# Which of the scan's waits VectorE's scan instruction carries itself

### What does this kernel compute?

```python
def step(h, inp):
    u_t, d_t, b_t, c_t = inp
    dA = jnp.exp(d_t[..., None] * A)
    dBu = (d_t * u_t)[..., None] * b_t[:, None, :]
    h = dA * h + dBu
    y = jnp.einsum('bdn,bn->bd', h, c_t)
    return (h, y)
```

### Which lines change?

The three waits that are always needed before a scan come in another order. As built, the scan carries the wait for dBu (`B_started`) itself in the loop, and the waits for first columns and decays stand in the separate wait instruction ahead of it. The work is the same.

```diff
             def scan(q, b, c, h):
                 m = 2 * (NB * CI * q + CI * b + c) + h
                 at_least(dve, sem("B_summed"), m - 3)
+                dve.wait_ge(sem("B_started"), m + 1)
                 dve.wait_ge(sem("B_carried"), m + 1)
                 dve.wait_ge(sem("B_decays"), m + 1)
-                dve.wait_ge(sem("B_started"), m + 1)
 
                 dve.tensor_tensor_scan(hb[(2 * c + h) % 4], dA[h], banks[:, 0:HN * TC], 0.0, ALU.mult, ALU.add)\
```

### What did one profiled run look like?

How to read it: one execution, slowest core, us unless ns; L and a number is a source line. 1 busy time by engine, 2 the same in 40 slices (tenths; PEclk the granted TensorE clock), 3 DMA queues, 4 the chain that set the end, 5 groups by cost and what they waited for, 6 DMA issues and landing times.

```text
span 6652.9 us, 84042 instructions
## 1 busy us (share of the span) xinstructions
PE 5246.4 (79%) x27178; PEld 4256.9 (64%) x27178; DVE 4796.0 (72%) x3417; ACT 3986.1 (60%) x8794; POOL 3866.1 (58%) x2095
## 2 busy tenths in 40 slices
PE   7999966676766676776667676765399999999999
PEld 5777745555555555555555555553298898898888
DVE  6666649999999999999999999996823323332332
ACT  3444447888888888888888888884033333332332
POOL 1111129999999999999999999994111111111111
PEclk9999976677777777777777777776699999999999
DMA  2333342222322222222222222222012222221220
GB/s 94 102 102 98 100 107 55 66 75 68 73 65 75 65 76 67 76 67 76 67 72 70 73 70 70 71 65 75 3 22 78 68 47 54 71 76 25 72 72 7
DMA packets 385320, 454.82 MB, mean 68 GB/s; under 512 B 30387, under 2 KB 312115, under 8 KB 384530
## 3 DMA queue, kind: packets, MB, share of 16 engines
q1 hardware_dynamic: 364946, 414.84, 22.0%
q0 software_dynamic: 20096, 36.68, 3.0%
HBM read 332.12 MB, written 122.88 MB: 68 GB/s over the span
## 4 chain that ended last, share of the span: by engine, by line
DVE 49%; PE 40%; POOL 4%; issue 3%; ACT 2%; DVEq 1%; DMA 0%; SPq 0%; POOLq 0%; ACTq 0%
DVE buffer L1589 30%; DVE banks L1578 16%; PE banks L1437 4%; PE banks L1439 4%; PE banks L1438 4%; PE banks L1419 4%; PE banks L1421 4%; PE banks L1420 4%; PE banks L1187 3%; PE banks L1189 3%; PE banks L1188 3%; PE banks L1196 2%; POOL buffer L603 2%; ACT buffer L913 1%; POOL buffer L618 1%
## 5 line engine op out<-in xcount | busy, mean ns | idle before, releaser
L603 POOL TENSOR_TENSOR buffer<-buffer 128x2048 f32<-128x2048 f32 x512 | 2320.5, 4537 | 121.0 <-ACT buffer L905 118.7
L1589 DVE TENSOR_TENSOR_SCAN buffer<-buffer,banks 128x2048 f32<-128x2048 f32 x512 | 2263.4, 4421 | 68.0 <-DVE banks L1578 0.5
L1255 PE MATMUL banks<-buffer 128*128 128x128 f32 x8192 | 1525.4, 364 | 709.1 <-POOL buffer L603 707.8
L1255 PEld LDWEIGHTS banks<-buffer 128*128 128x128 f32 x8192 | 1381.5, 193 | 867.4 <-POOL buffer L603 834.5
L913 ACT ACTIVATE buffer<-buffer 128x255 f32<-128x255 f32 x4096 | 1680.8, 493 | 0.0
L1578 DVE TENSOR_TENSOR banks<-banks,buffer 128x2040 f32<-128x2040 f32 x512 | 1167.6, 2281 | 0.0
L759 POOL DMA_INDIRECT out_dram<-buffer x80 | 130.4, 1630 | 1578.2 <-DVE buffer L1841 1207.0
L1130 ACT ACTIVATE buffer<-banks,buffer 128x256 f32<-128x256 f32 (+1 forms) x640 | 296.1, 465 | 1193.6 <-PE banks L1421 1193.6
L1419 PE MATMUL banks<-buffer 128*128 128x256 f32 (+1 forms) x2560 | 712.8, 278 | 1.5 <-DVE buffer L1800 1.5
L1421 PE MATMUL banks<-buffer 128*128 128x256 f32 (+1 forms) x2560 | 712.4, 278 | 0.0
L1420 PE MATMUL banks<-buffer 128*128 128x256 f32 (+1 forms) x2560 | 711.8, 278 | 0.0
(11 more groups left out here) (210 smaller groups left out, 8889.7 us busy)
## 6 DMA issues: line engine op xcount, KB each, us to landing
buffer<-xdbl_d SPq DMA_DIRECT2D x256, 384.0 KB, 6.9
buffer<-in_w SPq DMA_DIRECT2D x64, 1024.0 KB, 7.5
z_d<-buffer SPq DMA_DIRECT2D x32, 1024.0 KB, 5.8
u_d<-buffer SPq DMA_DIRECT2D x32, 1024.0 KB, 5.8
buffer<-u_d SPq DMA_DIRECT2D x256, 128.0 KB, 2.2
buffer<-xdbl_d SPq DMA_DIRECT2D x128, 256.0 KB, 4.9
buffer<-z_d SPq DMA_DIRECT2D x256, 128.0 KB, 2.1
buffer<-in_x SPq DMA_DIRECT2D x32, 512.0 KB, 4.7
```

The lines of the kernel that those rows point to most:

```text
L603: pool.tensor_tensor(hv, hv, Crep[b][:, h * HN:(h + 1) * HN, :], ALU.mult)\
L1255: ins = pe.matmul(yT_ps[:, a * P:(a + 1) * P], seg(hb[(2 * c + h) % 4])[:, k, a * P:(a + 1) * P], ident, start=False, stop=(h == 1 and k = ...
L1589: dve.tensor_tensor_scan(hb[(2 * c + h) % 4], dA[h], banks[:, 0:HN * TC], 0.0, ALU.mult, ALU.add)\
```

### How fast was the old version?

| what | value |
|---|---|
| time, median of three | 6655.1 us (6653.71 to 6655.67) |
| the profiled execution: its time, its span | 6654.58 us, 6652.9 us |
| VectorE busy over the span | 4796.0 us (72%) |
| scan, L1589 | 512 x 4.421 us |
| dBu, L1578 | 512 x 2.281 us |
| GpSimd busy over the span | 3866.1 us (58%) |
| product with C on GpSimd, L603 | 512 x 4.537 us |

### Faster or slower?

The edit saved 0.64% of the run time.

| | before | after |
|---|---|---|
| median | 6655.39 us (6653.71 to 6656.21) | 6612.7 us (6610.5 to 6613.72) |
| span of the profiled execution | 6652.9 us | 6608.8 us |
| all scans: idle just before them | 68.0 us | 21.4 us |
| first scan to last scan, start to start | 971.8 to 4562.0 us | 971.2 to 4517.5 us |

The ratio is 0.9936, 95% interval [0.9919, 0.9953]: faster by 0.64%, 42.7 us. The scans now take 3546.3 us from first to last instead of 3590.2; these 43.9 us are nearly all of the 44.1 us between the two spans.

A forecast was written before the change was run, and what follows sets the result against it. The prediction took VectorE to be the limit in the scan stage, losing time in its own hand-over from dBu to scan. 42 us gained less 1 us given back: 6655.1 - 41 = 6614 us, range 6605 to 6640.

The forecast's parts named there:

- The hand-over between VectorE's own instructions is what the change shortens.: Scan stage, dBu to scan on VectorE: the gap, partly L1587's wait instruction, should fall to that before the first columns (L1575).
- A wait that the instruction carries itself costs 0.04 us, one in a separate instruction 0.13 us, by the hand-over from the scan to the first columns.: VectorE's loop: idle time of 0.132 us before each scan against 0.039 us before first columns, 0.093 us less a scan.
- 0.093 us in 448 scans are 42 us.: VectorE's loop of 14 x 32 = 448 scans: 0.093 us saved at each, 42 us in all.
- The unrolled first and last steps give nothing.: Unrolled first and last steps: waits on constants are packed differently there, so no gain was counted.
- 1 us is given back where GpSimd's small product (L592) over ScalarE's copy of it (L932) comes late.: Tightest return path shown, ending 1.3 us before the first columns start: 1 us taken off for steps where it binds.
- GpSimd's idle time is enough.: GpSimd in the loop: 84.8 us idle before its product, twice what is taken away, but spread unevenly.

### Why was the prediction right?

6614 us were predicted, in a range of 6605 to 6640, and 6612.7 us measured. The main cause of the gain is that VectorE's scan no longer stands behind a wait instruction (one that only waits, ahead of it in VectorE's queue) that can finish only after dBu, VectorE's operation just before, has finished: the gap from dBu to the scan fell from 0.132 to 0.035 us in 448 scans of the loop, 43.6 us in all, and VectorE waits there for another engine in only 8 places, 3.1 us together. That the time came within 2 us of the forecast is partly luck: two terms were missed by 2 to 3 us each, in opposite directions.

- *The hand-over between VectorE's own instructions is what the change shortens.* Right. The idle time before the scans in the loop fell from 59.1 to 15.5 us, while the operations kept their 4.42 and 2.28 us. The other explanation, that the scan had been late because it carried the wait for the first columns, is out: with the wait for ScalarE's decays in the scan and the one for dBu back in the wait instruction, the kernel took 6653.16 us, as before (0.9999 [0.9989, 1.0008]).
- *A wait that the instruction carries itself costs 0.04 us, one in a separate instruction 0.13 us, by the hand-over from the scan to the first columns.* Right for the wait instruction of dBu, and the price shows at another hand-over too: with the first columns' wait for the scan put into a wait instruction in 224 places, the gap rose there by 0.07 us and the time by 13.1 us above the changed kernel's. That one held a single wait and cost less than the 0.093 us for one with two.
- *0.093 us in 448 scans are 42 us.* Right in size: 43.6 us of idle time went. The scan's gap became 0.035 us, a little below the 0.039 us that were taken from the first columns.
- *The unrolled first and last steps give nothing.* Too low by 3 us: of the 46.6 us of idle time that went before all scans, 3.0 lie outside the loop. dBu stayed in the wait instruction there, but as the second of its two waits, behind the decays, instead of as the first. That this order counts was shown in the loop: with dBu as the second of the two waits and the scan as before the change, the gap was 0.090 us and the time 6641.12 us.
- *1 us is given back where GpSimd's small product (L592) over ScalarE's copy of it (L932) comes late.* The place was right, the term mis-sized, and the way there another: VectorE waited 8 times in the loop, 3.1 us in all, for ScalarE's copy. At the wait looked at, the small product had ended at 3017.51 and the copy began only at 3021.48, behind eight exponentials (3.28 us) of ScalarE's own queue. ScalarE was late because it had waited 2.42 us for a matmul (L1239) that stood in TensorE's queue behind the sums over GpSimd's large product with C (L603, until 3009.16). So GpSimd's load did come back to VectorE, by that longer way. This miss and that of the unrolled steps cancel: 46.6 us gained before the scans less 3 us before the first columns is 43.6 us, against 44.1 us between the spans.
- *GpSimd's idle time is enough.* Right: it fell from 84.8 to 46.1 us in the loop, VectorE's scans never waited for TensorE's sums there, and the eight waits above are all that came back.

The Trainium skill, Perfetto Trace Analysis, section "DVE / Act Engine Instruction", says that the sequencer pushes such an instruction into a hardware wait queue, where its semaphore wait takes place; the 0.02 us by the chain from the end of dBu to the start of a scan that carries this wait fit that, though no run shows the queue itself. The Trainium skill, VectorE: DVE Perf Modes, section "Rules for kernel authors", advises for chained operations to "Minimize op *count*, not sems"; this case changed neither number, and the same operations with the same semaphores took 42.7 us less with the waits in another place, so the place of a wait counts beside the two numbers.

### What carries over to other kernels?

Where one engine is busy without a break and hands over to itself by semaphores, look at the gap before each of its instructions in the chain of waits: a wait instruction in the chain between two operations is a sign that the wait which comes true last stands in it and not in the operation. Let the operation itself carry that wait and put those that are true earlier into the separate instruction; if it must stand in the wait instruction, let it come there behind those that are true earlier (0.090 us a scan here, against 0.132 in front). The worth is the gap times the count, as long as the other engines have idle time left, which is read from the groups of the next busiest engine.

### What did the hardware show that was not expected?

The order of two waits inside one wait instruction counts. With dBu first and another wait second the gap to the scan was 0.132 us, with dBu second 0.090 us, and 0.035 us with the scan carrying it. With dBu alone in one wait instruction and another behind that, the gap was 0.19 us by the chain, where 0.12 us by the chain is the 0.132 of above. It looks as if the waits were gone through one after the other, the second only when the first is true. This is read from the records and not proven by them. Before the change the wait instruction shows 49 to 50 ns, all after dBu. With the same two waits in the other order, the decays first and dBu second, it shows about 2.28 us in the loop, as long as dBu itself; in the unrolled steps after the change, where they also stand in this order, 1.75 to 2.13 us. Here are the answers for L1587: before (1200 to 4300 us), then with the order turned round (1200 to 4290 us; duration ns min/median/max):

```profile
L1587 DVEq EVENT_SEMAPHORE  x441: 49/50/50, 1204.6 to 4293.7; - x147
```

```profile
L1587 DVEq EVENT_SEMAPHORE  x443: 1850/2281/2290, 1203.6 to 4289.6; - x148
```
